# Cross-attention: each query's maximum and inverse sum widened by a store and a repeated load, not by TensorE transposes

### What does this kernel compute?

```python
def _L0_xattn_ref(latents, context, Wq, Wk, Wv, Wo):
    ...
    hidden_states = jnp.concatenate([context, latents], axis=1)
    q = (latents @ Wq).reshape(b, q_len, N_KV_HEADS, N_GROUPS, HEAD_DIM)
    k = (hidden_states @ Wk).reshape(b, kv_len, N_KV_HEADS, HEAD_DIM)
    v = (hidden_states @ Wv).reshape(b, kv_len, N_KV_HEADS, HEAD_DIM)
    scores = jnp.einsum('bqhgd,bkhd->bhgqk', q, k) * scale
    attn = jax.nn.softmax(scores.astype(jnp.float32), axis=-1).astype(q.dtype)
    out = jnp.einsum('bhgqk,bkhd->bqhgd', attn, v)
    out = out.reshape(b, q_len, N_HEADS * HEAD_DIM)
    return out @ Wo
```

### What does the change do?

The transposes that spread the maximum, and those that spread the inverse of the sum, are gone. SyncE stores the 112 x 4 values to DRAM and loads them back with the 448 values repeated on each of 128 partitions; `shift` and `divide` read that tile. To make the stored order the order of the queries, the first transposes take every fourth column. ScalarE's copy of the output out of PSUM is gone, and `divide` reads it there. The splitting of the next context is placed elsewhere in ScalarE's and GpSimd's programs. In the query projection the last six pairs of heads are unrolled, and the splitting of the next stage's weights and context and the values of the tail tokens are put between them.

```diff
@@ query_projection: TensorE; the other engines' loops are split at the same points @@
-            pe.wait_ge(x_lo, DC)
-            with pe.Fori(0, NP - 1) as i:
-                two_heads(i)
-            pe.wait_ge(tails_ok, 2)
-            pe.wait_ge(next_w_lo, 2)
-            for g in range(TAIL_GROUPS):
...
-            two_heads(NP - 1)
+            pe.wait_ge(x_lo, DC)
+            with pe.Fori(0, LOOP) as i:
+                for k in range(2):
+                    head(i, k)
+            for n in range(2 * (NP - LOOP)):
+                head(LOOP + n // 2, n % 2)
+                if n in (7, 8, 9):
+                    tail_values(n - 7)
...
@@ cross_attention: tiles @@
+        iwide = m.sb("inv_wide", [P, NQ])
+        mwide = m.sb("max_wide_in", [P, NQ])
         ost = m.sb("out_stage", [P, 2, NQ])
         bank = m.ps("bank", [P, NBANK, BANK])
-        wide = m.ps("max_wide", [P, BANK])
+        wide = m.ps("max_turned", [P, BANK])
         acc = m.ps("out", [P, 2, BANK])
 
         idn_in = m.sem("ident_in")
...
+        def every_fourth(tile, q):
+            return tile[:].rearrange("p (t q) -> p q t", q=4)[:, q]
...
@@ SyncE @@
+            def widen_max(unit, j):
+                k = j % 2
+                need(sp, rmax_ok, unit, NJ, j + 1)
+                sp.nop().then_inc(issue, 1)
+                sp.dma_start(max_dram[k].rearrange("(p q) -> p q", p=PAIR), rmax[:]).then_inc(max_out, 16)
+                need(sp, max_out, unit, 16 * NJ, 16 * (j + 1))
+                sp.nop().then_inc(issue, 1)
+                sp.dma_start(mwide[:], max_dram[k:k + 1].broadcast_to([P, NQ])).then_inc(max_in, 16)
+            def widen_inverse(unit, j):
+                k = (j - 1) % 2
+                need(sp, rinv_ok, unit, NJ, j)
+                sp.nop().then_inc(issue, 1)
+                sp.dma_start(inv_dram[k].rearrange("(p q) -> p q", p=PAIR), rinv[:]).then_inc(inv_out, 16)
+                need(sp, inv_out, unit, 16 * NJ, 16 * j)
+                sp.nop().then_inc(issue, 1)
+                need(sp, o_ok, unit, NJ, j - 1)
+                sp.nop().then_inc(issue, 1)
+                sp.dma_start(iwide[:], inv_dram[k:k + 1].broadcast_to([P, NQ])).then_inc(inv_in, 16)
...
                         need(sp, s_ps, unit, CHUNKS, j * NCH)
                         sp.nop().then_inc(issue, 1)
                         queries(seq + (j + 1) // NJ, (j + 1) % NJ)
-                    if j == 0 and not last:
+                    if j == 1 and not last:
                         for g in (0, 1):
                             need(sp, c_lo, unit, CX, 0)
                             sp.nop().then_inc(issue, 1)
                             load(seq + 1, g)
+                    widen_max(unit, j)
                     if not (first and j == 0):
+                        widen_inverse(unit, j)
                         store(unit, j)
                     if j == 0:
                         tail_values(unit)
...
@@ GpSimd @@
             def run(unit, first, last):
                 for j in range(NJ):
+                    if j == NJ - 1 and not last:
+                        low_ctx(unit, 3)
                     for part in range(NPART):
-                        if j == 2 and not last and part < 2:
-                            low_ctx(unit, part)
                         sums(unit, j, part)
+                        if j == 2 and not last and part == 1:
+                            low_ctx(unit, 0)
+                            low_ctx(unit, 1)
                     if j == 2 and not last:
                         low_ctx(unit, 2)
-                        low_ctx(unit, 3)
 
             nc.gpsimd.memset(vtail[:].bitcast(F32), 0.0).then_inc(zero_ok, 1)
...
@@ ScalarE @@
-            def out_raw(unit, j):
-                need(act, pv_ok, unit, CHUNKS, j * NCH)
-                need(act, o_ok, unit, NJ, j - 1)
-                nc.scalar.activation(oraw[:], acc[:, (j - 1) % 2, 0:NQ], ACT.Copy).then_inc(acc_out, 1)
...
-                    if j == NJ - 1 and ctx_next and c in (8, NCH - 1):
-                        high_ctx(unit, 2 if c == 8 else 3)
+                    if j == NJ - 1 and ctx_next and c == NCH - 1:
+                        high_ctx(unit, 2)
                 if j % 2 == 0:
                     for n in range(NV):
                         if after:
                             high_kv(unit, j, n)
-                        if n == 0 and before:
-                            out_raw(unit, j)
                         if n == 1:
-                            if j == 2 and ctx_next:
-                                high_ctx(unit, 0)
                             exponentials(unit, j, 0)
                             high_weights(unit, j, 0)
                         if n == 2:
                             exponentials(unit, j, 1)
                             high_weights(unit, j, 1)
-                            if j == 2 and ctx_next:
-                                high_ctx(unit, 1)
                         if n == 3:
                             exponentials(unit, j, 2)
                             exponentials(unit, j, 3)
+                            if j == 2 and ctx_next:
+                                high_ctx(unit, 0)
                         if n == 4:
                             high_weights(unit, j, 2)
+                        if n == 5 and j == 2 and ctx_next:
+                            high_ctx(unit, 1)
                 else:
                     for n in range(NK):
                         if after:
                             high_kv(unit, j, n)
-                        if n == 0 and before:
-                            out_raw(unit, j)
+                        if n == 1 and j == NJ - 1 and ctx_next:
+                            high_ctx(unit, 3)
                         if n == 2:
                             exponentials(unit, j, 0)
                             high_weights(unit, j, 0)
...
@@ VectorE @@
                 w = CW[c0]
-                need(dve, mb_ps, unit, NJ, j + 1)
+                need(dve, max_in, unit, 16 * NJ, 16 * (j + 1))
                 nc.vector.tensor_tensor(pr[0:w, c0:c1], pr[0:w, c0:c1],
-                                        wide[0:w, 0:NQ].unsqueeze(1).broadcast_to([w, c1 - c0, NQ]),
+                                        mwide[0:w].unsqueeze(1).broadcast_to([w, c1 - c0, NQ]),
                                         ALU.subtract).then_inc(sub_ok, 1)
...
             def divide(unit, j):
 
-                need(dve, sb_ps, unit, NJ, j)
-                need(dve, acc_out, unit, NJ, j)
+                need(dve, inv_in, unit, 16 * NJ, 16 * j)
+                need(dve, pv_ok, unit, CHUNKS, j * NCH)
                 need(dve, o_out[(j - 1) % 2], unit, 16 * NJ // 2, 16 * ((j - 1) // 2))
-                nc.vector.tensor_tensor(ost[:, (j - 1) % 2], acc[:, j % 2, 0:NQ], oraw[:], ALU.mult).then_inc(o_ok, 1)
+                k = (j - 1) % 2
+                nc.vector.tensor_tensor(ost[:, k], acc[:, k, 0:NQ], iwide[:], ALU.mult).then_inc(o_ok, 1)
...
@@ TensorE @@
             def turn_max(unit, j):
                 need(pe, max_ok, unit, NJ * NMAX, (j + 1) * NMAX)
-                need(pe, sub_ok, unit, NJ * NPART, j * NPART)
+                need(pe, rmax_ok, unit, NJ, j)
                 for q in range(4):
-                    last = nc.tensor.transpose(wide[0:PAIR, q * P:(q + 1) * P], mx[:, q * PAIR:(q + 1) * PAIR], idn[:])
+                    last = nc.tensor.transpose(wide[0:PAIR, q * P:(q + 1) * P], every_fourth(mx, q), idn[:])
                 last.then_inc(mt_ps, 1)
 
-            def widen(out, rows, done):
+            def turn_sum(unit, j):
+                need(pe, sum_ok, unit, NJ * NMAX, j * NMAX)
+                need(pe, o_ok, unit, NJ, j - 1)
                 for q in range(4):
-                    last = nc.tensor.transpose(out[:, q * PAIR:(q + 1) * PAIR], rows[:, q:q + 1].broadcast_to([PAIR, P]),
-                                               idn[0:PAIR, 0:PAIR])
-                last.then_inc(done, 1)
-            def wide_max(unit, j):
-                need(pe, rmax_ok, unit, NJ, j + 1)
-                widen(wide, rmax, mb_ps)
-            def turn_sum(unit, j):
-                need(pe, sum_ok, unit, NJ * NMAX, j * NMAX)
-                need(pe, acc_out, unit, NJ, j - 1)
-                for q in range(4):
-                    last = nc.tensor.transpose(acc[0:PAIR, j % 2, q * P:(q + 1) * P], su[:, q * PAIR:(q + 1) * PAIR], idn[:])
+                    last = nc.tensor.transpose(acc[0:PAIR, j % 2, q * P:(q + 1) * P], every_fourth(su, q), idn[:])
                 last.then_inc(st_ps, 1)
-            def wide_sum(unit, j):
-                need(pe, rinv_ok, unit, NJ, j)
-                widen(acc[:, j % 2], rinv, sb_ps)
 
             def period(unit, j, before, after):
...
                     if n == 0:
                         turn_max(unit, j)
                     if n == 1:
-                        wide_max(unit, j)
                         if before:
```

(126 more changed lines are left out.)

### What does the profiler show before the change?

The page is one execution under the profiler, slowest core; times in us unless marked ns, Lnnn a source line. Parts: engine busy times, 40 slices in busy tenths (PEclk is TensorE's granted clock), DMA queues, the critical chain, the costliest instruction groups (busy, mean ns, idle before and its releaser), DMA issues. The chain is left out here.

```text
span 3043.1 us, 53147 instructions
## 1 busy us (share of the span) xinstructions
PE 2884.8 (95%) x17052; PEld 2636.2 (87%) x17052; DVE 2167.4 (71%) x2655; ACT 1734.3 (57%) x2705; POOL 1570.7 (52%) x1154
## 2 busy tenths in 40 slices
PE   7996988999999999999999999999999999996999
PEld 6775978999999999989999999999999989985877
DVE  4552235888878788888887888878788888883344
ACT  2332234667666667666666766666666666663321
POOL 0002232657575657666665757574657676643230
PEclk9997999999999999999999999999999999997999
DMA  1115641112120202121111112120202121003621
GB/s 60 30 30 194 239 178 54 40 42 49 42 62 21 61 21 61 34 59 40 42 40 42 40 47 50 36 62 21 61 21 61 34 59 40 21 13 120 215 74 49
DMA packets 279031, 187.72 MB, mean 62 GB/s; under 512 B 217484, under 2 KB 248700, under 8 KB 277644
## 3 DMA queue, kind: packets, MB, share of 16 engines
q1 hardware_dynamic: 263808, 148.90, 17.7%
q10 hardware_dynamic: 14172, 32.51, 2.9%
q0 software_dynamic: 816, 3.19, 0.3%
HBM read 130.57 MB, written 50.86 MB: 60 GB/s over the span
## 5 line engine op out<-in xcount | busy, mean ns | idle before, releaser
L893 POOL TENSOR_TENSOR ca_keysum<-ca_keysum,ca_weights 128x448 f32<-128x448 f32 (+1 forms) x704 | 1119.8, 1591 | 59.7
L1070 DVE TENSOR_TENSOR ca_weights_lo<-ca_weights,ca_weights_hi 128x896 fp32r<-128x896 f32 x384 | 583.6, 1530 | 55.6 <-ACT ca_weights_hi L950 55.1
L932 ACT ACTIVATE ca_weights<-ca_bank 128x448 f32<-128x448 f32 (+1 forms) x832 | 443.2, 541 | 252.9 <-PE ca_bank L88 238.9
L1038 DVE TENSOR_TENSOR ca_keymax<-ca_bank,ca_keymax 128x448 f32<-128x448 f32 (+1 forms) x704 | 437.3, 621 | 71.7 <-ACT ca_weights L932 48.6
L1049 DVE TENSOR_TENSOR ca_weights<-ca_weights,ca_max_wide 128x1792 f32<-128x1792 f32 (+1 forms) x256 | 419.1, 1658 | 77.7 <-PE ca_max_wide L1217 77.7
L86 PE MATMUL ca_bank<-split_w_hi,split_ctx_hi 128*128 128x256 f32 x1536 | 443.1, 288 | 4.7 <-DVE ca_keymax L1038 3.2
L88 PE MATMUL ca_bank<-split_w_hi,split_ctx_lo 128*128 128x256 f32 x1536 | 431.1, 281 | 0.0
L87 PE MATMUL ca_bank<-split_w_lo,split_ctx_hi 128*128 128x256 f32 x1536 | 430.1, 280 | 0.0
L950 ACT ACTIVATE ca_weights_hi<-ca_weights 128x896 fp32r<-128x896 f32 x384 | 364.6, 949 | 103.8 <-PE ca_out L88 78.7
L890 POOL TENSOR_TENSOR ca_keysum<-ca_weights 128x448 f32<-128x448 f32 x64 | 74.2, 1160 | 617.3 <-ACT ca_weights L938 617.3
L86 PE MATMUL ca_bank<-split_ctx_hi,split_w_hi 128*128 128x384 f32 (+1 forms) x1024 | 356.0, 348 | 9.6 <-DMA ca_ident<-ident 9.6
(11 more groups left out here) (180 smaller groups left out, 5577.0 us busy)
## 6 DMA issues: line engine op xcount, KB each, us to landing
split_ctx_raw<-ctx SPq DMA_DIRECT2D x45, 768.0 KB, 5.7
q<-qp_q_stage_hi ACTq DMA_DIRECT2D x32, 448.0 KB, 2.5
q<-qp_q_stage_lo ACTq DMA_DIRECT2D x32, 448.0 KB, 2.6
ca_q_hi<-q SPq DMA_DIRECT2D x64, 224.0 KB, 3.4
ca_q_lo<-q SPq DMA_DIRECT2D x64, 224.0 KB, 3.7
oT<-ca_out_stage SPq DMA_DIRECT2D x64, 224.0 KB, 2.8
oe_o_raw<-oT SPq DMA_DIRECT2D x32, 448.0 KB, 3.6
split_ctx_raw<-ctx SPq DMA_DIRECT2D x15, 696.0 KB, 4.6
```

The costliest lines, as they stand in the source:

```text
L893: nc.gpsimd.tensor_tensor(su[0:w], su[0:w], pr[0:w, c], ALU.add).then_inc(sum_ok, 1)
L932: nc.scalar.activation(pr[0:w, c], bank[0:w, c % NBANK, 0:NQ], ACT.Copy).then_inc(s_out, 1)
L1038: nc.vector.tensor_tensor(mx[0:w], bank[0:w, c % NBANK, 0:NQ], pr[0:w, 0] if c == 1 else mx[0:w], ALU.max).then_inc(max_ok, 1)
L1070: nc.vector.tensor_tensor(ptl[:, s], pr[:, c:c + 2], pth[:, s].bitcast(F32), ALU.subtract).then_inc(lo_ok, 1)
```

### How fast was the old version?

| what | value |
|---|---|
| median of 3 runs | 3040.76 us (3039.88 to 3051.44) |
| the profiled execution's own time | 3044.85 us |
| its span in the trace | 3043.1 us |
| busy over the span: PE, DVE, ACT, POOL | 95%, 71%, 57%, 52% |
| mean granted TensorE clock | 0.979 of full speed |
| window 1540 to 1710 us: PE, DVE, ACT, POOL busy of 170.00 us | 165.76, 140.58, 110.92, 104.35 us |
| DMA, mean over the span | 62 GB/s |
| PE's wait for the low values of the tail tokens (query projection) | 8.4 us, once |

### What was expected?

TensorE was taken as nearly always at work, VectorE close behind; after the change TensorE waits for VectorE in both kinds of period. From 112 us, a third and 10 us came off, 51 us uncollected: 3095 us, range 3000 to 3165.

### Did it help?

Slower: a run takes 10.7% more time than it did.

The changed kernel takes 3366.27 us (median of 4, 3364.06 to 3375.92) beside 3040.32 us before: 326 us more, a ratio of 1.1069 (95% interval 1.104 to 1.1098). That is 5.1 us for each of the 64 periods.

What follows compares the result with a forecast made beforehand.

Steps and rivals of the forecast that it cites:

- two thirds of 112 us, less 10 us: Cross-attention: 3.5 us a pair over 32 pairs, a third taken off for the score stage, 10 us for the projection.
- The two DMAs take an estimated 5.4 us: Between maximum and first shift: store about 2.0 us, load 3.4 us; VectorE idles 4.3 and 3.6 us more.
- Later waits in the stage absorb some 3.4 and 1 us: VectorE's value and key periods: later waits absorb part of the added idle time, leaving 0.9 and 2.6 us.
- the score stage a third of the rest: Cross-attention: a third of the 112 us left over 32 pairs is taken off as absorbed by the score stage.
- The removed transposes bring at most 51 us: TensorE, 64 periods: eight of sixteen transposes go, at most 0.8 us a period; not collected where TensorE waits for VectorE.
- The inverse's way adds little: Later in the cross-attention: the inverse also goes by DMA, its divide comes just when it lands; no size given.
- Some 10 us from the query projection: Query projection: its rearrangement should give some 10 us more.
- The strongest way to the other side: Two DMAs take 4 us or less, slack hides them, removed transposes and projection show almost in full: near 2985 us.

### Why was the prediction wrong?

The direction was right: slower was forecast as the likeliest, with 3095 us and at most 3165 us. The time is 3366 us. The prediction's own terms give some 3105 us and not 3095 (two thirds of 112 us, less 10 us, on top of 3041 us), which changes nothing here.

The main cause of the measured outcome is the store and load between the maximum and the first shift. VectorE waits for it 333.0 us in 64 periods, 5.2 us each, where it waited 77.7 us for transposes. With only the maximum's way put back to transposes the kernel took 3070 us in place of 3366; with the store and load still running but nobody waiting for them, and a fixed tile subtracted in place of the maximum, 3062 us.

- **The two DMAs take an estimated 5.4 us, so VectorE idles 4.3 and 3.6 us more: right.** The trace of one value and key period has 5.18 and 4.91 us of idle time ahead of the shift, 4.07 and 3.58 us more than the 1.11 and 1.33 us before. This term was sized from a small store and a load of the same size, and it held.
- **Later waits in the stage absorb some 3.4 and 1 us, and the score stage a third of the rest, and nothing else is added: wrong, and this is the step that failed.** The forecast was a net cost of some 2.3 us for a pair of periods, 75 us in all. The way of the maximum cost 296 us, 9.3 us a pair, more than the 7.65 us of added idle time, so something was added and not only absorbed. Taken away one behind the other, the parts are these: 123 us for the shift's operand in SBUF, then 57 us for TensorE's clock, and 116 us, 3.6 us a pair, for what is left, where the forecast had 2.3. So the absorption was taken somewhat too large, and the two effects of the next points, 180 us together, stood at nothing. The slack was counted on VectorE alone, from its old idle times.
- **The shift's operand went from PSUM to SBUF: not seen.** The diff shows it in one line. The shift of 20 partitions went from 601 to 1571 ns, that of 128 x 1792 from 2010 to 2191 ns, and GpSimd's first sum from 1160 to 2320 ns. With the wait kept and the operand in PSUM (partial maxima, the true ones left out) the kernel took 3243 us, 123 us less. Without the wait slow shifts of this kind go with a time of 3062 us, so the wait must first have used up the slack.
- **TensorE's waits were counted as their own length: too little.** Two waits of 2.29 and 1.31 us with a little work between them were followed by matmuls at the clock of 1.2 GHz, 0.38 us apart in place of 0.20. With unused transposes laid into the waits the granted clock of 600 to 2400 us rose from 0.92 to 0.98 and the kernel took 3293 us, 73 us less; on the kernel with the operand in PSUM the same was worth 57 us, from 3243 to 3186 us. The trace of before held a warning: around its longest wait for low values, 1.98 us, the clock of 1293 to 1300 us is 0.76. It stood almost alone there, since the clock of 600 to 2400 us is 0.99; with waits of this size in nearly every period it became a cost of its own. The savings of the single runs on the changed kernel (304, 123 and 73 us) sum to more than the loss and can't be added.
- **The removed transposes bring at most 51 us, and they are not collected: right.** TensorE ends its stage earlier and waits; its waits for low weights grew from 7.4 to 198.7 us.
- **The inverse's way adds little: wrong, though not by the term that was priced.** Its divide waited for the load once, 5.2 us. But with the maximum by transposes and the context's splitting in its old places, where only the inverse's way sets the cross-attention apart from before, the kernel still took 37 us more than before, though its query projection is shorter, and its cross-attention 48 us more (2359 after 2311 us). Most of it stands in one wait of TensorE for each sequence that has no releaser in the profile, 51.3 us in all against 10.0 us before. Its cause is open; at the return of the loop near 1333 us three packets of the instruction queue come in the 10 us ahead of the matmul, where before there are two.
- **Some 10 us from the query projection: the right sign, and too small.** From its first product to the first of the cross-attention TensorE takes 173 us in the changed kernel, where it took 192.5, 19 us less. The 8.4 us wait for the tail tokens' low values is gone from the trace. The gain was not run alone.

The strongest way to the other side, that slack hides the two DMAs and the time ends near 2985 us, needed them to take 4 us; they took 5.

### What carries over to other kernels?

Before a short on-chip step is replaced by a trip through memory, look at who waits for it and in what order that engine works: 4 us of added wait in an in-order engine that was 82% busy (600 to 2400 us) became 4.6 us a period here. Slack read from one engine's idle time is no budget for a delay, as the engines behind it wait too, and a TensorE that waits may come back at half its clock. When an operand moves from PSUM to SBUF, price the instruction again, and the GpSimd work beside it.

### What did the runs show of the hardware?

- A two-operand VectorE instruction on 20 partitions took 601 ns with one operand in PSUM and 1571 ns with both in SBUF, while GpSimd was summing both times. GpSimd's first sum, beside the large instructions of the same kind, took 2320 ns in place of 1160 ns.
- A store of 112 x 4 values and a load that repeats them on 128 partitions took 5.1 us from the first issue (1699.50) to the shift's start (1704.59); the load was issued 1.47 us behind the store, and the median load took 3.6 us to land.
- The granted clock fell to 0.50 behind waits of 2.29 and 1.31 us with about 1.5 us of matmuls between them (1717.00 to 1718.49), and to 0.76 over 1293 to 1300 us around a single wait of 1.98 us in the kernel before.
- At the return of the loop over sequences TensorE waited for nothing that the profile names: 10.0 us in 13 places, at most 0.9 us, before the change, and 51.3 us in 11 places, at most 5.7 us, with the inverse by store and load, the maximum by transposes and the context's splitting in its old places.
